# Wide experts: sigmoid as exp(-ln(1+exp(-g))) on ScalarE, copies moved to VectorE, one more step between stages, weight ring of eight

## The diff under test

In the wide experts, the reciprocal on DVE is replaced by two activations on ACT, ln and then exp with scale -1. The copy of turned x moves from ACT to DVE; the copy of y is made by ACT for even blocks and by DVE for odd ones, with a semaphore for each. The transposes of inner values follow three steps behind gate/up instead of two, and down four instead of three. The ring of weights has eight slots instead of four, and the wait for the load before stands ahead of the issue of the next load instead of behind it. ACT's function tables are loaded by hand, at the start of a stage or behind the one function that needs another.

```diff
 def norm_scales_scalar(act, nc, k, var_ready, sqrt_ready):
+    nc.scalar.preload_act_table_set(ROOT_SET)
     act.wait_ge(var_ready, 1)
     nc.scalar.activation(k.deviation[:, :], k.veps[:, :], ACT.Sqrt).then_inc(sqrt_ready, 1)
+    nc.scalar.preload_act_table_set(POWER_SET)
...
-        RING = 4
+        RING = 8
...
         def _(pool):
             def load(e, turn, n):
+                if not isinstance(e, int) or e >= 1:
+                    before = turn if n > 0 else turn - 1
+                    pool.wait_ge(w_loaded[(n - 1) % RING], (before + 1) * 48)
+                    pool.sem_inc(w_ready, 1)
                 if not isinstance(e, int) or e >= RING:
...
                 pool.dma_start(wd[:, n * DN:(n + 1) * DN], down_in[ds(e, 1)].rearrange("a p n -> (a p) n")).then_inc(w_loaded[n], 16)
-                if not isinstance(e, int) or e >= 1:
-                    before = turn if n > 0 else turn - 1
-                    pool.wait_ge(w_loaded[(n - 1) % RING], (before + 1) * 48)
-                    pool.sem_inc(w_ready, 1)
...
-                need(pe, y_ready, i - 1)
+                need(pe, y_ready[n % 2], turn * (U // 2) + n // 2)
...
-                if inside or 2 <= i < N + 2:
-                    turn_inner(i - 2, n - 2)
+                if inside or 3 <= i < N + 3:
+                    turn_inner(i - 3, n - 3)
...
+            def make_log(i, n):
+                act.wait_ge(below_ready, i + 1)
+                need(act, sigmoid_ready, i - 1)
+                nc.scalar.activation(log[n % 2][:, :], below[n % 2][:, :], ACT.Ln).then_inc(log_ready, 1)
+
+            def make_sigmoid(i, n):
+                act.wait_ge(log_ready, i + 1)
+                need(act, silu_ready, i - 1)
+                nc.scalar.activation(sigmoid[n % 2][:, :], log[n % 2][:, :], ACT.Exp, scale=-1.0).then_inc(sigmoid_ready, 1)
...
             def step(i, turn, n):
                 inside = not isinstance(i, int)
                 if inside or i < N:
+                    keep_gate_up(i, n)
+                if inside or 1 <= i < N + 1:
+                    make_log(i - 1, n - 1)
+                if inside or i < N:
                     make_power(i, n)
-                if inside or 2 <= i < N + 2:
-                    keep_inner(i - 2, n - 2)
-                if inside or i + 2 < N:
-                    keep_rows(i + 2, n + 2)
-                if inside or i >= 3:
-                    keep_y(i - 3, turn + (n - 3) // U, n - 3)
+                if inside or 1 <= i < N + 1:
+                    make_sigmoid(i - 1, n - 1)
+                if inside or 3 <= i < N + 3:
+                    keep_inner(i - 3, n - 3)
+                if (inside or i >= 4) and n % 2 == 0:
+                    keep_y(i - 4, turn - 1, n)
...
         @block.vector
         def _(dve):
+            def keep_rows(i, n):
+                dve.wait_ge(xT_made, i + 1)
+                need(dve, gu_made, i - 1)
+                nc.vector.tensor_copy(xT[n % 2][:, :], bank_x[n % 2][:, 0:H]).then_inc(xT_kept, 1)
...
-                nc.vector.reciprocal(sigmoid[m][:, :], below[m][:, :]).then_inc(sigmoid_ready, 1)
...
             def step(i, turn, n):
                 inside = not isinstance(i, int)
                 if inside or i < N:
                     add_one(i, n)
-                if inside or i >= 1:
+                if inside or 1 <= i < N + 1:
+                    make_silu(i - 1, n - 1)
+                if inside or i + 2 < N:
+                    keep_rows(i + 2, n + 2)
+                if inside or 1 <= i < N + 1:
                     make_inner(i - 1, n - 1)
-                if inside or i < N:
-                    make_silu(i, n)
+                if (inside or i >= 4) and n % 2 == 1:
+                    keep_y(i - 4, turn - 1, n)
...
-        k.mix0 = Mixture(nc, sb, "mix0", E0, K0, BF16, T, 0, 3)
+        k.mix0 = Mixture(nc, sb, "mix0", E0, K0, BF16, T, 0, 4)
```

More of the change, by code:

```diff
@@ L15 @@
 ds = bass.ds
+SINE_SET, TANH_SET, ROOT_SET = "trig_and_small", "exp_and_others", "sqrt_and_others"
+POWER_SET, SIGMOID_SET = "natural_log_exp_and_others", "sigmoid_and_others"
 P = 128
@@ L154, in _ @@
         def _(act):
+            nc.scalar.preload_act_table_set(TANH_SET)
             act.wait_ge(gates_loaded, 32)
@@ L792, in wide_experts @@
         below = [sb(f"below{n}", [P, I0], BF16) for n in range(2)]
+        log = [sb(f"log{n}", [P, I0], F32) for n in range(2)]
         sigmoid = [sb(f"sigmoid{n}", [P, I0], BF16) for n in range(2)]
@@ L805, in wide_experts @@
         gu_made, gu_kept, power_ready = sem("gu_made"), sem("gu_kept"), sem("power_ready")
-        below_ready, sigmoid_ready, silu_ready = sem("below_ready"), sem("sigmoid_ready"), sem("silu_ready")
+        below_ready, log_ready = sem("below_ready"), sem("log_ready")
+        sigmoid_ready, silu_ready = sem("sigmoid_ready"), sem("silu_ready")
         inner_ready = sem("inner_ready")
         innerT_made, innerT_kept = sem("innerT_made"), sem("innerT_kept")
-        y_made, y_ready = sem("y_made"), sem("y_ready")
+        y_made = sem("y_made")
+        y_ready = [sem(f"y_ready{n}") for n in range(2)]
         y_stored = [sem(f"y_stored{n}") for n in range(U)]
@@ L825, in load, with save @@
                 sp.dma_start(xs[n][:, :], mix.sorted[ds(at, P), :]).then_inc(x_loaded[n], 16)
-            def save(i, n):
-                sp.wait_ge(y_ready, i + 1)
+            def save(i, turn, n):
+                sp.wait_ge(y_ready[n % 2], turn * (U // 2) + n // 2 + 1)
                 sp.dma_start(mix.results[ds(i * P, P), :], ys[n][:, :]).then_inc(y_stored[n], 16)
@@ L833, in step @@
                 if not isinstance(i, int) or i >= LATE:
-                    save(i - LATE, (n - LATE) % U)
+                    save(i - LATE, turn + (n - LATE) // U, (n - LATE) % U)
             for n in range(U):
@@ L840, in _ @@
             for i in range(N - U - LATE, N):
-                save(i, i % U)
+                save(i, i // U, i % U)
             for n in range(U):
@@ L891, in turn_inner, with down @@
                 mm.then_inc(innerT_made, 1)
-            def down(i, n, owner):
+            def down(i, turn, n, owner):
                 slot = owner % RING
                 pe.wait_ge(innerT_kept, i + 1)
-                need(pe, y_ready, i - 1)
+                need(pe, y_ready[n % 2], turn * (U // 2) + n // 2)
                 for c in range(2):
@@ L906, in step @@
                     gate_up(i, n, owners % PAIR)
-                if inside or 2 <= i < N + 2:
-                    turn_inner(i - 2, n - 2)
+                if inside or 3 <= i < N + 3:
+                    turn_inner(i - 3, n - 3)
                 if inside or LAG <= i < N:
-                    down(i - LAG, n - LAG, owners // PAIR)
+                    down(i - LAG, turn + (n - LAG) // U, (n - LAG) % U, owners // PAIR)
                 elif i >= N:
-                    down(i - LAG, n - LAG, pe.value_load(mix.owner[0:1, i - LAG:i - LAG + 1], min_val=0, max_val=E0 - 1))
+                    down(i - LAG, turn + (n - LAG) // U, (n - LAG) % U, pe.value_load(mix.owner[0:1, i - LAG:i - LAG + 1], min_val=0, max_val=E0 - 1))
                 if inside or i + 2 < N:
@@ L924, in _, with keep_gate_up @@
         def _(act):
-            def make_power(i, n):
+            def keep_gate_up(i, n):
                 act.wait_ge(gu_made, i + 1)
@@ L928, in make_power @@
                 nc.scalar.activation(gu[n % 2][:, :], bank_gu[n % 2][:, 0:W], ACT.Copy).then_inc(gu_kept, 1)
+            def make_power(i, n):
                 act.wait_ge(gu_kept, i + 1)
+                need(act, below_ready, i - 1)
                 nc.scalar.activation(power[n % 2][:, :], gu[n % 2][:, 0:I0], ACT.Exp, scale=-1.0).then_inc(power_ready, 1)
[L932 to L935, removed]
+            def make_log(i, n):
[6 more added lines that the diff above has]
+                nc.scalar.activation(sigmoid[n % 2][:, :], log[n % 2][:, :], ACT.Exp, scale=-1.0).then_inc(sigmoid_ready, 1)
             def keep_inner(i, n):
@@ L943, in keep_y @@
                 act.wait_ge(y_made, i + 1)
-                need(act, y_stored[n % U], turn * 16)
-                nc.scalar.activation(ys[n % U][:, :], bank_y[n % 2][:, :], ACT.Copy).then_inc(y_ready, 1)
+                need(act, y_stored[n], turn * 16)
+                nc.scalar.activation(ys[n][:, :], bank_y[n % 2][:, :], ACT.Copy).then_inc(y_ready[n % 2], 1)
             def step(i, turn, n):
@@ L949, in step @@
                 if inside or i < N:
+                    keep_gate_up(i, n)
+                if inside or 1 <= i < N + 1:
+                    make_log(i - 1, n - 1)
+                if inside or i < N:
                     make_power(i, n)
-                if inside or 2 <= i < N + 2:
-                    keep_inner(i - 2, n - 2)
-                if inside or i + 2 < N:
-                    keep_rows(i + 2, n + 2)
-                if inside or i >= 3:
-                    keep_y(i - 3, turn + (n - 3) // U, n - 3)
-            keep_rows(0, 0)
```

(38 more changed lines are left out.)

## The computation

```python
sorted_inputs = x2d[token_idx].astype(bfloat16)          # rows sorted by expert
w0 = ragged_dot(sorted_inputs, gate_k, group_sizes)      # 512 -> 192
w1 = ragged_dot(sorted_inputs, up_k, group_sizes)        # 512 -> 192
inter = silu(w0) * w1                                    # silu(g) = g / (1 + exp(-g))
expert_out = ragged_dot(inter, down_k, group_sizes)      # 192 -> 512
out = sum over the token's 8 choices of weight * expert_out
```

## Baseline

| | |
|---|---|
| time, median of 3 runs | 2693.23 us (2687.99 to 2697.25) |
| span of the profiled execution | 2692.3 us |
| wide experts, first gate/up to last down | 507.7 to 1027 us |
| PE busy over the whole span | 1767.5 us (66%) |
| DVE busy | 1521.4 us (57%) |
| ACT busy | 911.8 us (34%) |
| reciprocal of the wide experts, DVE | 192 x 1346 ns = 258.5 us |
| copies of turned x, ACT | 582 ns each, 111.7 us in all |
| copies of y, ACT | 588 ns each |
| gate/up matmuls, PE | 768, 159.9 us; PE idle before them 186.7 us |
| weight loads | 64 of three transfers, 192 KB each |

### One profiled run, no edit

How to read it: one execution, slowest core, us unless ns; L and a number is a source line. 1 busy time by engine, 2 the same in 40 slices (tenths; PEclk the granted TensorE clock), 3 DMA queues, 4 the chain that set the end, 5 groups by cost and what they waited for, 6 DMA issues and landing times. The chain is left out here.

```text
span 2692.3 us, 40326 instructions
## 1 busy us (share of the span) xinstructions
PE 1767.5 (66%) x8066; PEld 932.0 (35%) x8067; DVE 1521.4 (57%) x3105; ACT 911.8 (34%) x1676; POOL 607.9 (23%) x802
## 2 busy tenths in 40 slices
PE   3885054366666664424728899998686089999990
PEld 1444022244444443422302333333236044444440
DVE  3449743367677774665546887888555223333334
ACT  2221022377777784311204555555301001111110
POOL 0001577432222205771000111111101500000005
PEclk9885577699999997666857999999895599999995
DMA  3000465699999837991154566555320552241106
GB/s 98 0 4 0 150 228 199 135 190 186 183 184 175 165 101 278 413 411 51 47 97 73 87 88 87 81 78 83 53 67 4 222 227 99 96 172 47 47 24 191
DMA packets 279209, 344.51 MB, mean 128 GB/s; under 512 B 98268, under 2 KB 218652, under 8 KB 274972
## 3 DMA queue, kind: packets, MB, share of 16 engines
q1 hardware_dynamic: 173628, 214.99, 30.0%
q0 software_dynamic: 100352, 123.77, 20.0%
q10 hardware_dynamic: 5184, 5.25, 0.6%
HBM read 251.30 MB, written 126.22 MB: 140 GB/s over the span
## 5 line engine op out<-in xcount | busy, mean ns | idle before, releaser
L1690 DVE TENSOR_REDUCE xa_top<-xa_bank_u 128x1 f32<-128x512 f32 x568 | 367.8, 688 | 120.9 <-PE xa_bank_u L1547 118.1
L1666 ACT ACTIVATE xa_p<-xa_bank_s 128x1024 f32<-128x1024 f32 x264 | 257.4, 1022 | 219.3 <-PE xa_bank_s L1567 219.3
L2002 PE MATMUL ex_bank_h<-ex_w,ex_xT 128*128 x640 | 286.9, 601 | 9.1 <-POOLq L1979 4.8
L882 PE MATMUL ex_bank_gu<-ex_wgu,ex_xT 128*128 x768 | 159.9, 331 | 186.7 <-ACT ex_xT L935 162.3
L1547 PE MATMUL xa_bank_u<-xa_ks,xa_qs 96*128 96x512 bf16 x568 | 216.7, 407 | 71.9 <-DMA xa_ks<-xa_of_head_wide 44.0
L977 DVE RECIPROCAL ex_sigmoid<-ex_below 128x192 bf16<-128x192 bf16 x192 | 258.5, 1346 | 0.1
L2077 DVE TENSOR_TENSOR ex_glu<-ex_bank_h,ex_bias 128x512 f32<-128x512 f32 x40 | 27.7, 692 | 274.4 <-PE ex_bank_h L2002 274.4
L1536 POOL DMA_DIRECT2D attendedT<-xa_attended x128 | 62.3, 486 | 516.1 <-DVE xa_attended L1726 506.2
L2002 PEld LDWEIGHTS ex_bank_h<-ex_w,ex_xT 128*128 128x128 f32 x640 | 118.9, 191 | 153.3 <-issue 153.3
L1567 PE MATMUL xa_bank_s<-xa_qs,xa_ks 120*128 120x512 bf16 x528 | 159.2, 389 | 2.4 <-ACT xa_p L1666 2.4
L882 PEld LDWEIGHTS ex_bank_gu<-ex_wgu,ex_xT 128*128 128x128 bf16 x768 | 73.9, 96 | 238.4 <-issue 216.8
(11 more groups left out here) (268 smaller groups left out, 3047.1 us busy)
## 6 DMA issues: line engine op xcount, KB each, us to landing
ex_xs<-mix_sorted SPq DMA_DIRECT2D x192, 128.0 KB, 3.3
mix_results<-ex_ys SPq DMA_DIRECT2D x192, 128.0 KB, 3.8
tw_raw<-in_L_ffn_w_dram SPq DMA_DIRECT2D x10, 2048.0 KB, 24.6
w1T<-tw_w1T SPq DMA_DIRECT2D x8, 2048.0 KB, 15.5
ex_w<-w1T POOLq DMA_DIRECT2D x8, 2048.0 KB, 9.3
xa_qs<-query_parts SPq DMA_DIRECT2D x108, 128.0 KB, 5.2
xa_ks<-key_parts SPq DMA_DIRECT2D x108, 128.0 KB, 8.3
ex_wgu<-in_L_ffn_gate_proj_dram POOLq DMA_DIRECT2D x64, 192.0 KB, 4.5
```

The lines of the kernel that those rows point to most:

```text
L882: mm = nc.tensor.matmul(bank_gu[n % 2][:, 0:W], xT[n % 2][:, c * P:(c + 1) * P], wgu[:, ds(slot * GU + c * W, W)], start=(c == 0), stop=(c ...
L1666: nc.scalar.activation(p[half * QUAD + j][:, n * 2 * S:(n + 1) * 2 * S], bank_s[n][:, :], ACT.Exp).then_inc(exp_ready, 1)
L1690: nc.vector.tensor_reduce(top[:, j * HG + h:j * HG + h + 1], bank_u[u % 2][:, :], AX_X, ALU.max).then_inc(unit_used, 1)
L2002: mm = nc.tensor.matmul(bank_h[n % 2][:, half * I1:(half + 1) * I1], xT[n % 2][:, c * P:(c + 1) * P], w1[:, ds(slot * UP + c * W + half * ...
```

## Timing with the edit

Change in run time: +3.7%.

The changed kernel takes 2794.27 us (median of 4 runs, 2790.05 to 2802.29) against 2694.05 us before: ratio 1.0373, 95% interval 1.0346 to 1.0401, 100 us slower. The profiled execution has a span of 2800.8 us, 108.5 us more than before's.

The account below looks back on a forecast made before the run. It took weight loads, one in flight at 7.4 us per expert, as the bound: last landing at 973 us plus 91 us of blocks ends the stage 37 us later, less perhaps 7; 2720 us, 8 in 10 between 2675 and 2755.

Parts of the forecast that it names:

- TensorE's own queue sets the pace, so relief of DVE and ACT gives nothing: Wide experts' stage: the 0.81 us gap before gate/up is TensorE's own queue; sigmoid, copies and spacing give almost nothing.
- The new work fits under the pace: Wide experts, per block: new work about 2.2 us on ACT and 1.65 us on DVE, both under the pace.
- the estimated 600: Wide experts, DVE: each copy out of PSUM estimated at 0.6 us.
- The forecast's 1.65 us for DVE: Wide experts: DVE's new work per block, by listed durations and an estimated 0.6 us per copy out of PSUM.
- One load in flight is slower than the blocks, and eight slots don't help a loader that is the slower side: Wide experts' weights: awaiting load e-1 before issuing load e takes 7.4 us per expert, more than the blocks' 6.71.
- 7.4 us per expert: 7.0 for a lone load and 0.4 for the hand-off: Wide experts' loader: 7.0 us estimated alone plus 0.4 for waits and hand-off; last expert lands at 973 us.
- the forecast 2720: Whole kernel: predicted time 2720 us, 8 times in 10 between 2675 and 2755.
- The end of the stage, 35 blocks in 91 us: Wide experts after the last landing: some 35 blocks at 2.6 us remain, 91 us; stage ends near 1064.
- The count behind it: Wide experts: 59 experts taken as done at 917 us, used for the some 35 blocks remaining after the last landing.
- Earlier table loads and small effects give back 7 us: Whole kernel: earlier loads of ACT's tables and small effects give back perhaps 7 us of the 37 us lost.

## Afterwards

### Why the prediction was right in its direction and wrong in its size

The main cause of the measured 2794 us: the wait for load e-1 was moved ahead of the issue of load e, so that one expert's weights are in flight instead of two. An expert then takes 8.45 us of the loader where the blocks before asked for one every 6.71 us (59 loads between 520.96 and 917.09 us), and TensorE waits. Moving only that wait in the kernel before gave 2808.6 us (+4.3%); moving only that wait back in the changed kernel gave 2695.6 us, the time of before (2692.4).

- *TensorE's own queue sets the pace, so relief of DVE and ACT gives nothing.* This held. With the order of loads put back, the stage has 514.3 us from first to last gate/up, 513.7 before, although DVE lost its 1.35 us reciprocal. Loading the block's owner a second time in each step lengthened that kernel from 2695.6 to 2796.9 us (one run).
- *The new work fits under the pace.* It held: by the listed durations ACT has 491 + 355 + 353 + 351 + 366 + 585/2 = 2209 ns per block. DVE's copy of turned x took 420 ns and not the estimated 600, which makes DVE 228 + 258 + 420 + 248 + 683/2 = 1496 ns. (The forecast's 1.65 us for DVE is 1.62 by its own durations: 211 + 258 + 254 + 600 + 600/2.)
- *One load in flight is slower than the blocks, and eight slots don't help a loader that is the slower side.* The mechanism held: 8.45 us per expert with the eight slots of the changed kernel, 8.55 with the four of the kernel before when only the wait was moved in it.
- *7.4 us per expert: 7.0 for a lone load and 0.4 for the hand-off.* This is the step that failed. The lone load was right: 1.48 us of issues and a median of 5.5 us to landing, 6.98. The hand-off was taken as 0.4 us, from no row, and is about 1.45: after the landing GpSimd's queue wakes, signals, loads a number (0.29 to 0.43 us), does its register work and checks the slot before the next issue. Without the number and the slot's check, which the first eight loads skip, it was 0.6 us (landing signalled at 496.9, next issue at 497.49), near the forecast; what the forecast left out is the work for the slot. About one microsecond too little, 63 times: the loads took 541 us from the first issue to the last landing (488.5 to 1029.5, where the queue signals it) where 64 x 7.4 = 473.6 were forecast. These 67 us are most of the 74 us between the forecast 2720 and the measured 2794.
- *The end of the stage, 35 blocks in 91 us.* It was about 98 us (1029.5 to 1127.9) with 36 blocks still to go through gate/up. The count behind it has a slip of one: the last load waits for the slot of the load four before it, so 60 experts were done at 917 us and not 59.
- *Earlier table loads and small effects give back 7 us.* The stage began 11 us earlier: ACT's table loads in the whole trace went from 14 to 11, and those that stood in the attention over the context ahead of the stage, one behind each wait for TensorE, are gone. The first load of weights went out at 485.2 to 488.5 us in the four kernels with tables loaded by hand, and at 496.3 and 499.6 in the two without; that the tables are the whole of it was not tried. What lies behind the stage took 8.4 us more, so hardly anything of it reached the end.

The Trainium skill, "DMA: Bandwidth & Descriptors", section "Anatomy of one DMA", puts a fixed cost of about 2.0 us, mostly the wait until the write is confirmed, on each transfer that GpSimd issues. No row here splits a landing into that and the moving of bytes. What the trace shows is what waiting for each landing did to the queues: with one load in flight the share of the DMA engines fell from 1.04 to 0.81 and the rate from 185 to 141 GB/s (560 to 700 us), since nothing of the next load fills such a time.

What stays open: with the old order back, the kernel should have been some 10 us faster than before, because its stage began 12 us earlier and was no longer. In its trace the later attention stage, whose lines the change does not touch, took 556.0 us between the first and the last row maximum (1375.7 to 1931.7) where it took 541.9 before (1388.9 to 1930.8); the five traces beside before's have 546 to 559 us there. No run was made on that.

### What to carry to other kernels

Where transfers are awaited in order by the engine that issues them, issue the next before waiting for the last: a longer ring buys hardly anything while only one load is ever in flight (here 8.45 us per expert with eight slots and 8.55 with four). Cost the hand-over between a landing and the next issue from the queue's own rows (a semaphore, a load of a number, register work), since it is paid once per load and can be as long as the issue itself. And before relieving the engine with the longest instruction, look whether the idle time of the others ends with that engine or with their own queue.

### What the runs showed of the hardware that was not expected

A load of one number into a queue's registers is dear. The instructions of TensorE's queue at the line that loads the block's owner, kernel after (ns min/median/max):

```profile
L914 PEldq FUSED_REGOPS  x330: 42/151/168, 495.9 to 1120.1; - x165
L914 PEldq TENSOR_LOAD <-kept_mix_owners x192: 296/302/936, 495.3 to 1119.8; - x192
```

About 0.3 us for the load and 0.15 us for a register instruction behind it. A second such load in each step made the step 0.59 us longer, part of it by a lower clock (0.85 to 0.90 instead of 1.00).

Short of weights, TensorE also computes slower. Timeline of the kernel after, two groups of four matmuls for gate/up after waits, and the matmuls behind the second:

```profile
762.88 1.46 PE L891 MATMUL ex_bank_gu<-ex_wgu,ex_xT 128*128 x4 [4.72 <-POOLq L860]
...
770.39 0.83 PE L891 MATMUL ex_bank_gu<-ex_wgu,ex_xT 128*128 x4 [2.18 <-POOLq L860]
...
771.25 1.04 PE L907 MATMUL ex_bank_y<-ex_wd,ex_innerT 96*128 x2
...
773.19 1.44 PE L891 MATMUL ex_bank_gu<-ex_wgu,ex_xT 128*128 x4 [0.48 <-DVE ex_xT L989]
```

After 4.72 us without work the four matmuls took 1.46 us. After 2.18 us they took 0.83, but the slow level came a little later: down took 1.04 us where 0.60 is usual, and the next gate/up 1.44. The granted clock of the stage fell from 1.00 to about 0.8, a mix of the levels 1.2 and 2.4 GHz. The Trainium skill, "TensorE: Matmul & The Clock Gate", section "Part 1: The HAM clock gate", says that the throttled state is the default and that activity lifts it; these rows agree: the slow matmuls follow waits, and at 767.82 us, with no wait in between, four transposes of x took 0.39 us where they had taken 0.63 at 765.20. What the slow matmuls cost by themselves no run shows; the 8.45 us per expert add up from issue, landing and hand-over without them, and with the old order of loads put back the clock was at 1.00 again.
